# Ninety-two sets of two score blocks scored in the projections' PSUM bank, scaled by VectorE and raised to a power of two by GpSimd

### What is the reference?

```python
xn = _layernorm(x)
# attention: 16 heads of 64 features, ALiBi bias, no mask
kqv = xn @ W_kqv.T
score = einsum('bhsd,bhnd->bhsn', q, k) / 32 + slope[h] * (n - s)
s = einsum('bhsn,bhnd->bhsd', softmax(score), v)
# gate: a 3-cycle recurrent feed-forward on xn, each cycle
#   tf = sigmoid(gelu(gelu(gelu(out@w1)@w2)@w3)@w4)
#   out = out + coupling(tf, global net of the mean) * twist(out)
g = silu(out after 3 cycles)
return x + s * g
```

### Which lines change?

Of pairs 5, 7, 6 and 4, up to 3, 2, 2 and 2 sets of two key blocks per job no longer go to a PSUM slot and ScalarE. TensorE scores such a set into bank 7 between projection units; VectorE copies it as score * log2(e)/32 - 3 log2(e) into a float32 tile XC (4 of them); GpSimd raises 2 to it into a bf16 tile PX (8 of them); TensorE multiplies PX with the values at a set place in the job. The remaining blocks are split into groups anew. `rounds` keeps a forward clock of PE, ACT, DVE and POOL, from the constants in `US`, and places projection pieces, sets and output joins by it. There are 92 sets. The copies of the weight columns of V for pairs 6 and 4 move from GpSimd to VectorE. The core of the diff:

```diff
+NPX, NXC = 8, 4
+LOG2E = 1.0 / math.log(2.0)
 NXT, NXN, NPF, NPB, NST, NQL, NQR, NJN = 7, 8, 4, 6, 3, 3, 6, 3
 LAG = 5
+SPACE = 2
+CAP = {5: 3, 7: 2, 6: 2, 4: 2}
+US = {"pair": 0.11, "value": 0.0292, "V": 0.45, "K": 0.43, "Q": 0.43, "turn": 0.105, "seen": 0.28, "exp": 0.86, "exp0": 0.045,
+      "U": 0.62, "A": 0.37, "X": 0.62, "join": 0.85, "power": 6.0}
 NORM_ACT = 4
 FIRST = 3
...
+def set_aside(p, count):
+    out = []
+    blocks = [(hh, nt) for hh in range(2) for nt in range(N0[2 * p + hh], NT)]
+    for k in range(count):
+        mine = [x for x in blocks if x[0] == 0]
+        other = [x for x in blocks if x[0] == 1]
+        take = (mine if len(mine) >= len(other) else other)[-2:]
+        out.append(take)
+        blocks = [x for x in blocks if x not in take]
+    return blocks, out
...
-    def rounds(self, descs, todo):
-        n = (len(descs) + 1) // 2
-        need = {}
-        for i, d in enumerate(descs):
-            need.setdefault(("Q", d[0], d[1]), i // 2 - 2)
+    def pe_work(self, us, scores):
+        self.at["PE"] += us + (US["turn"] if scores != self.scoring else 0.0)
+        self.scoring = scores
+
+    def wait_until(self, engine, t):
+        self.at[engine] = max(self.at[engine], t)
+
+    def dve_work(self, t, us):
+        self.at["DVE"] = max(self.at["DVE"], t) + us
+        return self.at["DVE"] + 0.15
+
+    def fill(self, item):
+        u = item[1]
+        if u[0] == "X":
+            self.wait_until("PE", self.bank7_at)
+            self.pe_work(2 * US["pair"], True)
+            self.bank7_at = self.dve_work(self.at["PE"] + US["seen"], US["X"])
+            self.at["POOL"] = max(self.at["POOL"], self.bank7_at) + US["power"]
+            self.made[u] = self.at["POOL"] + 0.15
+        else:
+            if item[2] == 0:
+                self.wait_until("PE", self.bank7_at)
+            self.pe_work(US[u[0]], False)
+            if item[2] == item[3] - 1:
+                self.bank7_at = self.dve_work(self.at["PE"] + US["seen"], US["U"])
+        self.emit(item)
+
+    def next_aside(self, jobs, upto):
...
+    def next_aside(self, jobs, upto):
+        if len(self.aside_no) - sum(1 for x in self.av_at if isinstance(x, tuple)) >= NPX:
+            return None
+        for k, (p, c, half) in enumerate(jobs[:upto]):
+            if (p, c, half) in self.not_aside:
+                continue
+            n = sum(1 for x in self.aside_no if x[1:4] == (p, c, half))
+            if n < CAP.get(p, 0):
+                ready = ("Q", p, c) in self.uidx and all(u in self.uidx for cc in CH for u in self.k_units(p, cc))
+                before = sum(len(self.half_groups(*j)) for j in jobs[:k])
+                size = len(self.half_groups(p, c, half, n + 1))
+                needed = self.at["ACT"] + (before + size - 2 - SPACE * (CAP[p] - 1 - n)) * (US["exp"] + US["exp0"])
+                power = max(self.at["POOL"], self.at["PE"] + 1.2) + US["power"]
+                if ready and power + 1.0 < needed:
+                    return ("U", ("X", p, c, half, n), 0, 1)
+                if not ready:
+                    return None
+        return None
+
+    def rounds(self, jobs, todo):
+        total = sum(len(self.half_groups(*j)) for j in jobs)
+        start = {}
-            due[r] = max(due[r], i + 1)
-        done = 0
-        for r in range(n):
-            for d in descs[2 * r:2 * r + 2]:
-                g = self.score(d, self.turn % 3)
-                self.act.append(("E", g))
-                if g in self.late:
-                    self.act.append(self.late[g])
-                self.turn += 1
-            want = max(len(todo) * (r + 1) // n, max(due[:r + 1]))
-            self.values(len(self.groups) - LAG, todo[done:want])
-            self.join_some(1)
-            done = max(done, want)
+                for u in self.k_units(j[0], c):
+                    start.setdefault(u, n)
+            n += len(self.half_groups(*j))
+        due = [start.get(item[1], total) - 4 for item in todo]
+        for i in range(len(todo) - 2, -1, -1):
+            due[i] = min(due[i], due[i + 1] - 1)
+        done, scored, left, ahead = 0, 0, [], list(jobs)
+        weight = len(todo) / total
+        if not self.scored_any:
+            self.at.update(PE=0.0, ACT=0.0, DVE=0.0, POOL=0.0)
+        while left or ahead:
+            pair = []
+            for _ in range(2):
+                if not left and ahead:
+                    p, c, half = ahead.pop(0)
+                    count = sum(1 for x in self.aside_no if x[1:4] == (p, c, half))
+                    left = self.half_groups(p, c, half, count)
+                    self.now = (p, c, half, len(self.half_groups(p, c, half)) / len(left))
+                if left:
+                    d = left.pop(0)
+                    pair.append(d)
+                    g = self.score(d, self.turn % 3)
+                    self.wait_until("PE", self.slot_at[self.turn % 3])
+                    na = sum(1 for x in d[3] if x[0] == 0)
+                    self.pe_work(max(na, len(d[3]) - na) * US["pair"], True)
+                    width = 1 + max(x[2] for x in d[3]) - min(x[2] for x in d[3])
+                    self.wait_until("ACT", self.at["PE"] + US["seen"])
+                    self.idle += max(0.0, self.at["PE"] + US["seen"] - self.act_was) if self.scored_any else 0
+                    self.at["ACT"] += width * US["exp"] / 4 + US["exp0"]
+                    self.act_was = self.at["ACT"]
+                    self.slot_at[self.turn % 3] = self.made[g] = self.at["ACT"] + US["seen"]
+                    self.scored_any = True
+                    self.act.append(("E", g))
+                    if g in self.late:
+                        self.act.append(self.late[g])
+                    if g - self.ngl in (49, 97, 145):
+                        self.gp.append(("weights", (1, 6, 0)[(g - self.ngl) // 48 - 1]))
+                    self.turn += 1
+                    scored += self.now[3]
+            upto = len(self.groups) - LAG
+            behind = weight * scored - done
+            forced = sum(1 for i in range(done, len(todo)) if due[i] <= scored)
+            free = max(self.slot_at[self.turn % 3], self.slot_at[(self.turn + 1) % 3] - 2 * US["pair"], self.at["ACT"] - 0.6)
+            boundary = False
+            emitted = 0
+            while self.av_queue and self.av_queue[0][1] <= upto:
+                g = self.av_queue[0][0]
+                first = not isinstance(g, tuple) and self.groups[g][5]
+                if first and self.a_at > self.at["PE"] + 0.1:
+                    n = self.fills(todo, done, forced - emitted, behind - emitted, jobs_left(ahead), self.a_at + 0.25, 1)
+                    done += n
+                    emitted += n
+                self.next_values()
+                if first:
+                    self.wait_until("PE", self.a_at)
+                self.wait_until("PE", self.made[g])
+                if isinstance(g, tuple):
+                    self.pe_work(4 * US["value"], False)
+                    self.pe.append(("AX", g))
+                    continue
+                self.pe_work(2 * len(self.groups[g][3]) * US["value"], False)
+                self.pe.append(("AV", g))
+                if self.groups[g][6]:
+                    p, c, half = self.groups[g][:3]
+                    self.a_at = self.dve_work(self.at["PE"] + US["seen"], US["A"])
+                    self.dve.append(("A", self.groups[g][4]))
+                    if half == 1:
+                        self.join(p, c)
+                        if p == 7:
+                            self.join(FIRST, c)
+            done += self.fills(todo, done, forced - emitted, behind - emitted, jobs_left(ahead), free, 3)
+            if self.pending and self.at["DVE"] < self.at["PE"] + 0.9 and self.job_groups(
+                    self.av_queue[0][1] if self.av_queue else len(self.groups)) >= 4:
+                self.at["DVE"] = max(self.at["DVE"], self.at["PE"]) + US["join"] * (1.5 if self.pending[0][-1] == 0 else 1)
+                self.join_some(1)
+        for item in todo[done:]:
+            self.fill(item)
+
+    def fills(self, todo, done, forced, behind, jobs, free, most):
+        n = 0
+        for _ in range(most):
+            item = todo[done + n] if done + n < len(todo) else None
+            inside = item is not None and item[2] > 0
+            side = None if inside or len(self.groups) < self.ngl + 24 else self.next_aside(jobs, 3)
+            slack = free - self.at["PE"] + 0.0
+            if item is not None and n < forced:
+                pass
+            elif side and self.bank7_at < self.at["PE"] + 0.05 and slack > 2 * US["pair"] and (behind - n < 2.0 or item is None):
+                self.fill(side)
+                continue
+            elif item is None or behind - n < -1.0:
+                break
+            elif item[2] == 0 and self.bank7_at > self.at["PE"] + 0.05 and behind - n < 3.0:
+                break
```

(217 more changed lines are left out.)

24 lines of the change are left out of this document (18 added, 6 removed).

### What did one profiled run look like?

The page is one execution under the profiler, slowest core; times in us unless marked ns, Lnnn a source line. Parts: engine busy times, 40 slices in busy tenths (PEclk is TensorE's granted clock), DMA queues, the critical chain, the costliest instruction groups (busy, mean ns, idle before and its releaser), DMA issues.

```text
span 1504.0 us, 48421 instructions; the slowest of 8 cores (1470.6 to 1504.0 us)
## 1 busy us (share of the span) xinstructions
PE 1360.3 (90%) x17786; PEld 910.3 (61%) x17786; DVE 711.7 (47%) x1151; ACT 1326.9 (88%) x1970; POOL 302.7 (20%) x496
## 2 busy tenths in 40 slices
PE   4999999999999989699899999999999898988886
PEld 2656788888888866455565555555545555545453
DVE  5772375788888887312212133333233322234444
ACT  3786677889999986599999999999999999999996
POOL 3750053356565756200000000000000000000000
PEclk9887888889999999899999999999999999999998
DMA  8765000312323144221231022334221221113332
GB/s 241 211 131 91 30 1 16 99 58 71 100 62 109 58 134 109 101 76 42 65 65 51 23 72 72 87 95 117 81 65 44 65 65 44 44 44 93 98 87 64
DMA packets 127039, 119.68 MB, mean 80 GB/s; under 512 B 5472, under 2 KB 112224, under 8 KB 126560
## 3 DMA queue, kind: packets, MB, share of 16 engines
q1 hardware_dynamic: 124224, 105.45, 23.7%
q0 software_dynamic: 2592, 11.14, 4.6%
HBM read 92.06 MB, written 35.65 MB: 85 GB/s over the span
## 4 chain that ended last, share of the span: by engine, by line
PE 69%; ACT 14%; issue 9%; POOL 3%; DVE 2%; DMA 1%; DVEq 0%; ACTq 0%; SPq 0%; POOLq 0%
PE PS L1048 19%; PE PS L1064 14%; PE PS L1117 10%; PE PS L1027 10%; ACT PB L1233 10%; PE PS L1075 9%; PE PS L1019 3%; PE PS L1128 2%; PE PS L984 1%; ACT H L1289 1%; ACT H L1299 1%; ACT TY L1353 1%; ACT U L1260 1%; DVE AVS L1463 1%; ACT V L1255 1%
## 5 line engine op out<-in xcount | busy, mean ns | idle before, releaser
L1233 ACT ACTIVATE PB<-PS 128x1024 bf16<-128x1024 f32 (+2 forms) x960 | 844.6, 1126 | 24.4 <-PE PS L1048 24.0
L1048 PE MATMUL PS<-QR,KT 64*128 64x256 bf16 x3392 | 325.5, 273 | 49.4 <-ACT PB L1233 33.9
L1064 PEld LDWEIGHTS PS<-VB,PB 128*128 128x128 bf16 x6784 | 237.2, 97 | 93.5 <-issue 82.3
L1064 PE MATMUL PS<-VB,PB 128*128 128x66 bf16 x6784 | 285.3, 194 | 4.2 <-issue 3.8
L1048 PEld LDWEIGHTS PS<-QR,KT 64*128 64x128 bf16 x3392 | 124.4, 94 | 234.1 <-issue 208.5
L1027 PE MATMUL PS<-XB,WP 128*128 128x512 bf16 (+3 forms) x712 | 202.4, 376 | 12.1 <-DVE QR L1438 7.1
L1117 PE MATMUL PS<-H,W 128*128 128x256 bf16 x1536 | 194.5, 285 | 0.1
L1117 PEld LDWEIGHTS PS<-H,W 128*128 128x128 bf16 x1536 | 155.1, 102 | 24.8 <-issue 0.9
L1463 DVE COPY AVS<-PS 128x264 f32<-128x264 f32 x112 | 48.4, 432 | 241.2 <-PE PS L1064 241.2
L1278 ACT ACTIVATE H<-U,biases_s 128x256 bf16<-128x256 f32 x256 | 113.8, 517 | 6.5 <-DVE U L1576 4.5
L1289 ACT ACTIVATE H<-PS,biases_s 128x256 bf16<-128x256 f32 x192 | 80.6, 474 | 26.5 <-PE PS L1117 26.3
(11 more groups left out here) (139 smaller groups left out, 1738.2 us busy)
## 6 DMA issues: line engine op xcount, KB each, us to landing
XT<-x SPq DMA_DIRECT2D x32, 512.0 KB, 5.5
XF<-x SPq DMA_DIRECT2D x32, 512.0 KB, 4.7
g_s<-Y SPq DMA_DIRECT2D x32, 512.0 KB, 3.8
XJ<-x SPq DMA_DIRECT2D x64, 256.0 KB, 3.4
GJ<-g_s SPq DMA_DIRECT2D x64, 256.0 KB, 4.0
out<-SST SPq DMA_DIRECT2D x64, 256.0 KB, 2.3
WP<-wp POOLq DMA_DIRECT2D x7, 768.0 KB, 9.3
s_s<-SSTF SPq DMA_DIRECT2D x8, 256.0 KB, 5.1
```

The source lines that it names most:

```text
L1048: i = TE.matmul(PS[:, 1024 * P.slot[g] + 256 * b:1024 * P.slot[g] + 256 * (b + 1)], k_at(p, nt, nt + 1)[hh * 64:(hh + 1) * 64, :], q[hh * ...
L1064: i = TE.matmul(BANK[6][:, (2 * j + hh) * VW:(2 * j + hh + 1) * VW], probs(g)[:, b * 256 + j * 128:b * 256 + (j + 1) * 128], v_at(p, nt, n ...
L1233: SE.activation(out=probs(g)[:, 256 * lo:256 * hi], in_=PS[:, 1024 * P.slot[g] + 256 * lo:1024 * P.slot[g] + 256 * hi], func=AF.Exp, bias= ...
```

### How long did it take before?

| | before |
|---|---|
| time, median of 3 runs | 1479.89 us (1478.41 to 1482.04) |
| profiled execution, span of its slowest core | 1504.0 us |
| median span of cores 0 to 3 / 4 to 7 in it | 1476.0 / 1489.4 us |
| PE busy | 1360.3 us (90%) |
| ACT busy | 1326.9 us (88%) |
| DVE busy | 711.7 us (47%) |
| POOL busy | 302.7 us (20%) |

### What was expected?

ScalarE was taken to set the pace, busy for 98.4 and 99.8 of 100 us in steady attention. The terms gave 1479.9 - 43 + 12 = 1449 us; predicted 1450 us, range 1436 to 1472.

### Did it help?

Run time went up by 462.1%.

The kernel before took 1479.57 us (median; 1478.41 to 1482.04), the changed one 8316.69 us (8306.25 to 8319.02). The ratio is 5.6206, with a 95% interval of 5.6127 to 5.6286: 6837 us were added. Run again beside the experiments, the kernel before took 1478.55 us (1477.82 to 1478.61).

The account below looks back on a forecast made before the run.

Parts of the forecast that it names:

- The price of the power: On GpSimd, each of 92 powers may take 7 us; no row prices it, and the program assumes 6.0 us.
- The way to the other side: Powers well over 7 us, or slowing VectorE: TensorE waits 92 times 0.6 us, kernel near 1492 us; chance of slower 0.09.
- What ScalarE is relieved of: 184 blocks, the worth of 46 full groups, leave ScalarE: 38 to 43 us removed, all on the path.
- What of it arrives: Of the 43 us, 10 to 15 lost to late powers and piled-up pieces at TensorE; new placement small either way.
- That powers of 7 us would fit: GpSimd, idle in steady attention, could take 92 powers of perhaps 7 us each, spread over some 700 us.
- That TensorE and VectorE have room: TensorE gains 9 us within some 15% slack per round with a piece; VectorE, about 30% busy, gains 63 us of copies.

### Why was the prediction wrong?

The prediction was 1450 us (1436 to 1472), with a chance of 0.86 for faster; 8316.69 us were measured. Its claims, in order:

**The price of the power: this step failed.** The change gives GpSimd 92 powers of two, one for each set of two score blocks. The prediction let each take 7 us, took the program's assumption of 6.0 us beside it, and said that no row prices it. One power of 128x512 takes 81.9 us, 92 of them 7534 us. This is the main cause of the measured time: GpSimd works on them one behind the other, and every other engine waits. With a multiplication of 1.04 us (median) in the power's place, and all else left, the kernel took 1439.73 us. In a run with other powers in single sets, one of 512 columns took 81.97 us and one of 128 columns 21.17 us; half of the partitions, a constant exponent and the element as the base left 512 columns at 81.9 to 82.4 us. So the cost is one for each column of the power as such, (81.97 - 21.17)/384 = 0.158 us. That no row prices it was false as well. The normalisation of the kernel before raises 128x2 elements to -0.5 on GpSimd, and multiplies 128x2 elements beside it. The rows of the reciprocal deviation's tile in the kernel before (shortest, median and longest ns, starts, form):

```profile
L844 POOL TENSOR_TENSOR rcol<-pw x16: 699/703/723, 11.6 to 101.9; 128x2 f32<-128x2 f32 x16
L847 POOL TENSOR_TENSOR nmr<-pw,rcol x16: 194/195/196, 12.4 to 102.8; 128x2 f32<-128x2 f32 x16
```

The same form of instruction takes 508 ns longer for two columns when it is a power. 508/2 x 512 = 130 us would have been the estimate, some 60% too high (0.254 us a column against a measured 0.158), but it puts 92 powers at several thousand microseconds and the verdict at once on the other side.

For scale, the Trainium skill (GPSIMD Engine Reference, section 3.1, Elementwise) states about 2.6 cycles an element for a two-input instruction on GpSimd. At the 1.2 GHz that the Trainium skill (Advanced Engine Details and Errata, Clock Domains) states for GpSimd, 512 columns come to 1.1 us, an estimate. The multiplications agree, at a median of 1.04 us; the power is 79 times that.

**The way to the other side.** The prediction named it: powers longer than assumed let GpSimd fall behind, and TensorE waits for them set after set. The mechanism is what the trace shows, but it was sized at 92 waits of 0.6 us and 1492 us. The trace has 70 waits of TensorE for a set's powers, 5056.5 us in all, and 22 of VectorE for a free input tile of GpSimd's, 1652.2 us: 73 us each on the mean.

**What ScalarE is relieved of.** 38 to 43 us were forecast. With the placement alone (no set put aside) ScalarE's 960 exponentials of the seven head pairs are busy for 843.3 us, with the sets and a multiplication in the power's place 918 of them for 808.4 us:

```profile
L1475 ACT ACTIVATE PB<-PS 128x1024 bf16<-128x1024 f32 (+3 forms) x918 | 808.4, 1023 | 18.0 <-PE PS L1259 14.5
```

That is 34.9 us less, somewhat under the forecast. Consecutive exponentials overlap in the trace, and a stall undoes the overlap, so part of what stalls cost may stand in this busy time.

**What of it arrives.** The prediction kept 31 us of the 43 and counted nothing for the new placement of the projection pieces by a forward clock. Both terms were off. The kernel before took 1478.55 us, the placement alone 1458.18 us and, with the sets and a multiplication, 1439.73 us: the placement is worth 20.4 us and the sets 18.5 us. The total of 39 us is nearer to the 30 us of the forecast than either of its terms, and that is luck: the sets brought 18.5 us where 31 were counted, and the placement 20.4 where nothing was. ScalarE's idle time ahead of these exponentials rose from 4.0 to 18.0 us when the sets came in. The 34.9 us less 14.0 of idle time, 0.4 of a later start and some 2 us of a longer end are the 18.5 us by which the two traces differ (1456.6 and 1438.1 us).

**That powers of 7 us would fit.** The prediction spread 92 powers over some 700 us. The nearest run does six multiplications for each set, which hold GpSimd for some 7.2 us a set, and took 1468.61 us: 0.7% faster than the kernel before, but slower than with no set at all (1458.18 us). The 92 sets do fit into the whole stretch. They don't fit from 620 to 800 us, where one set comes in 6.3 us: GpSimd is full there, and ScalarE lost most of the 28.9 us between this run and the single multiplication. Whether powers of 6.0 us, for which the order was planned, would fit is open.

**That TensorE and VectorE have room.** Right, but for the 14 us above, for which ScalarE waits on TensorE's scores. With the multiplication, TensorE, the extra score matmuls included, still lets ScalarE be busy for 96.65 to 98.52 us in each 100 us from 700 to 1400 us. VectorE's copy of a set takes 692 ns against the 0.69 us that was forecast.

### What carries over to other kernels?

Before work is moved to an engine that has idle time, take the price of that operation on that engine from a row, however small its tile; if two operations of one form stand side by side in a trace, their difference gives a first price of a column. An engine's idle share says nothing on what an operation costs there. In an order that is fixed when the program is built, an error in an assumed price turned into waits of all other engines here. Check a budget for the stretch where it is densest, not over the whole span: 92 sets of 7.2 us (662 us) fitted into some 750 us and still cost 28.9 us, most of it in the first 180.

### What did the runs show that was not expected?

The power on GpSimd costs by the column and not by the partition: 512 columns take 81.91 us on 64 partitions, as they do on 128.

GpSimd's multiplications slow VectorE where VectorE reads two SBUF tiles. The output's multiplication with its gate, kernel before (first) and with GpSimd multiplying six times for each set (second), by shortest, median and longest ns:

```profile
L1496 DVE TENSOR_TENSOR SST<-SST,GJ x64: 691/693/694, 661.8 to 1499.8; 128x512 f32<-128x512 f32 x64
```

```profile
L1755 DVE TENSOR_TENSOR SST<-SST,GJ x64: 691/1263/1501, 637.6 to 1463.2; 128x512 f32<-128x512 f32 x64
```

The median rises from 693 to 1263 ns. VectorE's copy of a set, which reads PSUM and no SBUF tile, stays at 691 ns in the same run. The Trainium skill (SBUF — State Buffer, Who interferes with whom) states that a VectorE instruction with two SBUF inputs contends with a GpSimd instruction that reads SBUF, and that one with at most one, outside VectorE's two-port modes, doesn't. The multiplications and the copy agree.

The power reads SBUF too, and here its contention shows in its first microsecond or so alone, so the rule doesn't hold for the rest of it. In the kernel with the powers the median of the same multiplication is 692 ns, with GpSimd busy for 94% of the span. The few slow ones begin just behind the start of a power, as here:

```profile
1169.62 81.94 POOL L1098 TENSOR_TENSOR PX<-twos,XC 128x512 bf16<-128x512 f32 x1
1169.87 1.35 DVE L1751 TENSOR_TENSOR SST<-SST,GJ 128x512 f32<-128x512 f32 x1
...
1171.30 0.69 DVE L1754 TENSOR_TENSOR SST<-SST,XJ 128x512 f32<-128x512 f32 x1
```

In this core's trace five of the 184 VectorE instructions with two tiles of 128x512 begin 0.26 to 0.48 us behind the start of a power; they take 1105 to 1354 ns and all end 1.6 us behind it. Those that begin 0.9 us behind a power's start or later take 691 to 694 ns. That GpSimd reads the operands at the power's start and then works without reading would fit this; no run tests it.
